# Eight PSUM banks dealt by phase, side work placed, and V in place of Q woven with attention, in a macaron block

**Profile.** How to read it: one execution, slowest core, us unless ns; L and a number is a source line. 1 busy time by engine, 2 the same in 40 slices (tenths; PEclk the granted TensorE clock), 3 DMA queues, 4 the chain that set the end, 5 groups by cost and what they waited for, 6 DMA issues and landing times.

```text
span 2319.9 us, 46040 instructions; the slowest of 8 cores (2311.1 to 2319.9 us)
## 1 busy us (share of the span) xinstructions
PE 1981.9 (85%) x18060; PEld 1612.4 (70%) x18060; DVE 991.1 (43%) x1835; ACT 668.7 (29%) x1820; POOL 528.4 (23%) x535
## 2 busy tenths in 40 slices
PE   2497988879889998778989999769998999978698
PEld 2475876767778876667777787658785776765666
DVE  5545345553542305653461413654263420464612
ACT  3443333332222213322232223423322221332310
POOL 3204001332321301341330400242321230023300
PEclk9898998989999999889999999889999999979899
DMA  4655392032303132031323122130331213201011
GB/s 133 196 145 177 116 283 81 2 109 110 121 30 142 74 145 75 1 109 54 112 90 146 74 79 105 38 107 12 142 109 73 91 56 120 81 20 50 25 74 41
DMA packets 44676, 217.20 MB, mean 94 GB/s; under 512 B 3274, under 2 KB 19886, under 8 KB 34222
## 3 DMA queue, kind: packets, MB, share of 16 engines
q1 hardware_dynamic: 44462, 214.26, 26.2%
HBM read 176.43 MB, written 37.82 MB: 92 GB/s over the span
## 4 chain that ended last, share of the span: by engine, by line
PE 67%; DVE 13%; issue 8%; ACT 5%; DMA 3%; POOL 3%; DVEq 0%; ACTq 0%; POOLq 0%; SPq 0%
PE gp L473 21%; PE gp L475 20%; PE gp L474 20%; DVE M L676 2%; DVE M L686 2%; DVE PT L818 1%; POOL Al L1053 1%; DVE kt L710 1%; DMA stg<-w_O 1%; PE sc L526 1%; DVE mx L790 1%; DMA stg<-w_K 1%; ACT wsl L860 1%; PE tr L543 1%; DVE PT L820 1%
## 5 line engine op out<-in xcount | busy, mean ns | idle before, releaser
L473 PE MATMUL gp<-Ah,wsl 128*128 128x200 bf16 (+2 forms) x4096 | 1148.8, 280 | 178.7 <-POOL Al L1053 129.4
L474 PE MATMUL gp<-Ah,wsl 128*128 128x200 bf16 (+2 forms) x4096 | 1148.8, 280 | 0.0
L475 PE MATMUL gp<-Al,wsl 128*128 128x200 bf16 (+2 forms) x4096 | 1147.9, 280 | 0.0
L473 PEld LDWEIGHTS gp<-Ah,wsl 128*128 128x128 bf16 x4096 | 410.6, 100 | 274.1 <-issue 191.4
L475 PEld LDWEIGHTS gp<-Al,wsl 128*128 128x128 bf16 x4096 | 409.7, 100 | 83.5 <-issue 1.5
L474 PEld LDWEIGHTS gp<-Ah,wsl 128*128 128x128 bf16 x4096 | 409.3, 100 | 82.8 <-issue 3.2
L473 PE MATMUL gp<-Bh,wsl 128*128 128x200 bf16 (+2 forms) x1024 | 286.1, 279 | 37.5 <-ACT kt L926 32.5
L474 PE MATMUL gp<-Bh,wsl 128*128 128x200 bf16 (+2 forms) x1024 | 286.4, 280 | 0.0
L475 PE MATMUL gp<-Bl,wsl 128*128 128x200 bf16 (+2 forms) x1024 | 286.3, 280 | 0.0
L1071 POOL TENSOR_TENSOR M<-M,ri 100x1000 f32<-100x1000 f32 (+1 forms) x42 | 77.3, 1842 | 605.1 <-DVE ri L804 605.1
L710 DVE TENSOR_TENSOR kt<-kt 128x200 f32<-128x200 f32 (+2 forms) x128 | 67.3, 526 | 340.2 <-ACT kt L926 340.2
(11 more groups left out here) (89 smaller groups left out, 2053.0 us busy)
## 6 DMA issues: line engine op xcount, KB each, us to landing
wsl<-sc_fr SPq DMA_DIRECT2D x14, 2048.0 KB, 8.9
wsl<-sc_fk SPq DMA_DIRECT2D x14, 2048.0 KB, 8.7
wsl<-sc_fv SPq DMA_DIRECT2D x14, 2048.0 KB, 8.2
wsl<-sc_K SPq DMA_DIRECT2D x6, 2048.0 KB, 8.6
wsl<-sc_V SPq DMA_DIRECT2D x6, 2048.0 KB, 8.2
wsl<-sc_Q SPq DMA_DIRECT2D x6, 2048.0 KB, 8.7
wsl<-sc_O SPq DMA_DIRECT2D x6, 2048.0 KB, 8.1
sc_fr<-wsl SPq DMA_DIRECT2D x2, 2048.0 KB, 14.1
```

The lines of the kernel that those rows point to most:

```text
L473: t.o.matmul(out, wpart(slot, 0, ci, d0), hi, start=(ci == 0), stop=False)
L474: t.o.matmul(out, wpart(slot, 1, ci, d0), hi, start=False, stop=False)
L475: ins = t.o.matmul(out, wpart(slot, 0, ci, d0), lo, start=False, stop=(ci == NCH - 1))
```

**Starting point.**

- median of 3 runs: 2319.7 us
- lowest run: 2319.52 us
- profiled execution: 2321.43 us, its span 2319.9 us (core 6, the slowest)
- spans of the 8 cores: 2311.1 to 2319.9 us
- TensorE matmuls busy: 1981.9 us, 85%
- VectorE busy: 991.1 us, 43%
- ScalarE busy: 668.7 us, 29%
- GpSimd busy: 528.4 us, 23%
- mean granted TensorE clock: 0.932

**Computes.**

```python
x = x + 0.5 * ffn(layernorm(x), W_r, W_k, W_v, mu_r, mu_k)
x = x + attn(layernorm(x), Wq, bq, Wk, bk, Wv, bv, Wo, bo)
x = x + 0.5 * ffn(layernorm(x), W_r, W_k, W_v, mu_r, mu_k)

def ffn(x, ...):                 # x_prev: x shifted by one position
    xr = mu_r * x + (1 - mu_r) * x_prev
    xk = mu_k * x + (1 - mu_k) * x_prev
    return sigmoid(xr @ W_r.T) * (square(relu(xk @ W_k.T)) @ W_v.T)

def attn(x, ...):                # chunks of 10, left context of 25
    scores = q @ k.T / 8 + mask
    return (softmax(scores) @ v) @ Wo.T + bo
```

**Patch.**

- Outside attention, projections and statistics take turns on all eight banks. In attention they have two, scores two sets of two (four banks), all transposes one, and the product with V one.
- `place` puts side steps at named projection steps instead of spreading them evenly. Statistics stand at one position, the four normalising steps together at the next, then mixes or splits.
- Q and V change places: Q's two halves are projected before attention, V's second half within it.
- In attention, a projection step stands between the two transposes of a unit; V's transposes are one step for each group of four chunks and stand after these. The eight exps of a unit are one step.
- At the start, both sums and statistics of the first half come in another order with the weight splits, and the mixes are woven with the second half's sums. Splits that are queued later follow the projections one by one in all cases.

```diff
-WORDER = ("fr", "fk", "fv", "K", "V", "Q", "O", "fr", "fk", "fv")
+WORDER = ("fr", "fk", "fv", "K", "Q", "V", "O", "fr", "fk", "fv")
...
+    def place(dense, at):
+
+        out = []
+        for n, d in enumerate(dense):
+            out += [d] + at.get(n, [])
+        return out
+
+    def chain(st, nm, mx, first, gap):
+
+        at = {first: list(st), first + 1: list(nm)}
+        for k, m in enumerate(mx):
+            at.setdefault(first + 2 + gap * k, []).append(m)
+        return at
...
     w0, s0 = wsplit(0), sums(0, 0)
-    order = [("xload", 0, 0), ("setup",), ("wstage", 0), ("wstage", 1), ("xload", 0, 1),
+    order = [("xload", 0, 0), ("setup",), ("wstage", 0), ("xload", 0, 1), ("wstage", 1),
              ("wstage", 2), ("wstage", 3)]
-    order += s0[:4] + w0[:1] + s0[4:] + w0[1:2] + stat(0, "f1", 0) + w0[2:]
-    order += norm(0, "f1", 0) + mix(0, "f1", 0)
+    order += s0 + w0[:2] + stat(0, "f1", 0) + w0[2:] + norm(0, "f1", 0)
+    order += weave(mix(0, "f1", 0), sums(0, 1))
     for i in range(NSUP):
         last = i == NSUP - 1
         nblk = len(blocks(i))
         if i == 0:
-            order += weave(proj(0, 0, 0), wsplit(1) + sums(0, 1) + stat(0, "f1", 1) + wsplit(2) + wsplit(3))
-            order += weave(proj(0, 1, 0), norm(0, "f1", 1) + mix(0, "f1", 1), 0, 7)
+            w1, w2, w3 = wsplit(1), wsplit(2), wsplit(3)
+            order += w1[:2]
+            order += place(proj(0, 0, 0) + proj(0, 1, 0),
+                           {0: w1[2:3] + stat(0, "f1", 1), 1: w1[3:], 2: norm(0, "f1", 1), 3: w2[:2], 4: w2[2:],
+                            6: mix(0, "f1", 1)[:1], 8: w3[:2] + mix(0, "f1", 1)[1:2], 9: w3[2:],
+                            10: mix(0, "f1", 1)[2:3], 12: mix(0, "f1", 1)[3:]})
         else:
-            order += weave(proj(i, 0, 0) + proj(i, 1, 0), norm(i, "f1", 1) + mix(i, "f1", 1), 0, 13)
+            order += place(proj(i, 0, 0) + proj(i, 1, 0),
+                           chain([], norm(i, "f1", 1), mix(i, "f1", 1), 0, 2))
         order += proj(i, 0, 1) + proj(i, 1, 1)
         order += proj(i, 2, 0)
-        order += weave(proj(i, 2, 1), stat(i, "at", 0) + norm(i, "at", 0) + split(i, 0))
-        order += weave(proj(i, 3, 0), stat(i, "at", 1) + norm(i, "at", 1) + split(i, 1))
-        order += [("vcarry_in", i)]
-        order += proj(i, 4, 0) + proj(i, 3, 1) + proj(i, 4, 1) + proj(i, 5, 0)
+        order += place(proj(i, 2, 1), chain(stat(i, "at", 0), norm(i, "at", 0), split(i, 0), 1, 0))
+        order += place(proj(i, 3, 0) + proj(i, 4, 0),
+                       chain(stat(i, "at", 1), norm(i, "at", 1), split(i, 1), 1, 1))
+        order += proj(i, 3, 1) + proj(i, 4, 1) + [("vcarry_in", i)] + proj(i, 5, 0)
 
         n = 2 * nblk
-        qb, oa = proj(i, 5, 1), proj(i, 6, 0)
+        vb, oa = proj(i, 5, 1), proj(i, 6, 0)
         for u in range(n + 2):
             dense = []
             if u < 4:
-                dense = [qb.pop(0), qb.pop(0)]
+                dense = [vb.pop(0), vb.pop(0)]
             elif u >= 6:
                 left = n + 2 - u
                 take_n = -(-len(oa) // left)
                 dense = [oa.pop(0) for _ in range(take_n)]
             if u < n:
-                if u % 2 == 0:
-                    order.append(("vt", i, u // 2))
-                order += [("sc", i, u // 2, u % 2), ("ex", i, u // 2, u % 2, 0)]
-                if len(dense) > 1:
-                    order.append(dense.pop(0))
-                order.append(("ex", i, u // 2, u % 2, 1))
+                order += [("sc", i, u // 2, u % 2), ("ex", i, u // 2, u % 2)]
+            if u >= 2:
+                order.append(("pt", i, (u - 2) // 2, u % 2, 0))
+            order += dense[:1]
+            if u >= 2:
+                order.append(("pt", i, (u - 2) // 2, u % 2, 1))
             if 0 <= u - 1 < n:
                 order.append(("rn", i, (u - 1) // 2, (u - 1) % 2))
-            if u >= 2:
-                order.append(("pt", i, (u - 2) // 2, u % 2))
-            order += dense
+            order += dense[1:]
+            if u < n:
+                order.append(("vt", i, u // 2, u % 2))
             if u >= 2:
                 order.append(("pv", i, (u - 2) // 2, u % 2))
-        assert not qb and not oa
+        assert not vb and not oa
         order += [("carry", i)]
-        order += weave(proj(i, 6, 1), stat(i, "f2", 0) + norm(i, "f2", 0) + mix(i, "f2", 0))
+        order += place(proj(i, 6, 1), chain(stat(i, "f2", 0), norm(i, "f2", 0), mix(i, "f2", 0), 0, 1))
         if not last:
             order += [("xload", i + 1, 0), ("xload", i + 1, 1)]
-        order += weave(proj(i, 7, 0) + proj(i, 8, 0), stat(i, "f2", 1) + norm(i, "f2", 1) + mix(i, "f2", 1), 0, 13)
+        order += place(proj(i, 7, 0) + proj(i, 8, 0),
+                       chain(stat(i, "f2", 1), norm(i, "f2", 1), mix(i, "f2", 1), 1, 2))
         order += proj(i, 7, 1)
         if last:
             order += proj(i, 8, 1) + proj(i, 9, 0) + [("ystore", i, 0)] + proj(i, 9, 1)
         else:
-            order += weave(proj(i, 8, 1), sums(i + 1, 0) + stat(i + 1, "f1", 0))
-            order += weave(proj(i, 9, 0), sums(i + 1, 1) + stat(i + 1, "f1", 1))
+            order += weave(proj(i, 8, 1), sums(i + 1, 0))
+            order += weave(proj(i, 9, 0), stat(i + 1, "f1", 0) + sums(i + 1, 1), 1)
             order += [("ystore", i, 0)]
-            order += weave(proj(i, 9, 1), norm(i + 1, "f1", 0) + mix(i + 1, "f1", 0), 0, 7)
+            order += place(proj(i, 9, 1),
+                           {0: norm(i + 1, "f1", 0), 1: mix(i + 1, "f1", 0)[:1], 2: mix(i + 1, "f1", 0)[1:2],
+                            3: stat(i + 1, "f1", 1) + mix(i + 1, "f1", 0)[2:3], 4: mix(i + 1, "f1", 0)[3:]})
         order += [("ystore", i, 1)]
...
+def deal_banks(order):
+
+
+
+
+    bank_of, before, held = {}, {}, {}
+    turn, inside, unit = 0, False, 0
+    for s in order:
+        if s[0] == "sc":
+            inside = True
+            mine = (2 + 2 * (unit % 2), 3 + 2 * (unit % 2))
+            unit += 1
+        elif s[0] in ("vt", "pt"):
+            mine = (6,)
+        elif s[0] == "pv":
+            mine = (7,)
+        elif s[0] == "carry":
+            inside = False
+            continue
+        elif s[0] in ("proj", "stat"):
+            size = 2 if inside else 8
+            mine = tuple((turn + k) % size for k in range(2 if s[0] == "stat" else 1))
+            turn += len(mine)
+        else:
+            continue
+        bank_of[s] = mine
+        before[s] = [held.get(b) for b in mine]
+        for k, b in enumerate(mine):
+            held[b] = (s, k)
+    return bank_of, before
...
-    gp = [nc.alloc_psum_tensor("gp%d" % k, [128, 512], F32) for k in range(3)]
-    scb = [nc.alloc_psum_tensor("sc%d" % k, [128, 512], F32) for k in range(2)]
-    trb = [nc.alloc_psum_tensor("tr%d" % k, [128, 512], F32) for k in range(2)]
-    pvb = nc.alloc_psum_tensor("pvb", [128, 512], F32)
+    ps_ = [nc.alloc_psum_tensor("ps%d" % k, [128, 512], F32) for k in range(8)]
...
         elif kind == "vt":
-            _, i, b = step
+            _, i, b, g = step
             q0, nq = blocks(i)[b]
             nk = nq + LC
             t.wait_ge(*in_d.at("all"))
             t.wait_ge(*car_v.at("vin", i))
-            t.wait_ge(*ev_a.at("v", i, 4, 1 if q0 + nq > HALVES[i][0] else 0, NCH - 1))
-            for g in range(2):
-
-                t.wait_ge(*al_v.before())
-                for c in range(4):
-                    ci = 4 * g + c
-                    ins = t.o.transpose(trb[g][0:nk, c * 128:(c + 1) * 128],
-                                        T[:, ci * TS + q0:ci * TS + q0 + nk], idf[:, :])
-                ins.then_inc(*vt_m.tick(i, b, g))
+            t.wait_ge(*ev_a.at("v", i, 5, 1 if q0 + nq > HALVES[i][0] else 0, NCH - 1))
+            bank_free(t, step)
+            for c in range(4):
+                ci = 4 * g + c
+                ins = t.o.transpose(bank(step)[0:nk, c * 128:(c + 1) * 128],
+                                    T[:, ci * TS + q0:ci * TS + q0 + nk], idf[:, :])
+            ins.then_inc(*vt_m.tick(i, b, g))
...
+            bank_free(t, step, 0)
+            bank_free(t, step, 1)
...
         elif kind == "pt":
-            _, i, b, g = step
+            _, i, b, g, k = step
             q0, nq = blocks(i)[b]
             nk = nq + LC
             u = unit(i, b, g)
             t.wait_ge(*nrm_p.at(i, b, g))
             t.wait_ge(*in_d.at("all"))
-            for k in range(2):
-                t.wait_ge(*al_v.before())
-                for c in range(4):
-                    hd = 4 * k + c
-                    ins = t.o.transpose(trb[k][0:nk, c * 128:c * 128 + nq],
-                                        eb[u % 3][0:nq, hd * 128:hd * 128 + nk], idf[0:nq, 0:nq])
-                ins.then_inc(*pt_m.tick(i, b, g, k))
+            bank_free(t, step)
+            for c in range(4):
+                hd = 4 * k + c
+                ins = t.o.transpose(bank(step)[0:nk, c * 128:c * 128 + nq],
```

(122 more changed lines are left out.)

11 lines of the change are left out of this document (3 added, 8 removed).

**After the run.** The kernel now needs 6.0% less time.

The kernel after takes 2179.7 us, the kernel before 2319.6 in the same comparison: a ratio of 0.940 (95% interval 0.938 to 0.942), 140 us or 6% faster.

A forecast was written before the change was run, and what follows sets the result against it. TensorE was taken as the bound, busy 1982 of 2320 us, with only waits and lost clock to win. 2320 - 125 (waits) - 40 (clock) - 5 (attention) = 2150; predicted 2155 us, range 2100 to 2225.

The forecast's parts named there:

- Boundary waits: Projection stages: of 187 us of TensorE waits (last mix 129.4, fk eviction 32.5, split before K 24.9), about 125 go.
- the chain itself and the start: What remains of the 187 us of waits: the chain of VectorE, ScalarE and GpSimd, and the kernel's start.
- The clock: Matmuls behind boundary waits run at half rate; about 2.5 us on each of some 16 vanishing waits, 40 us won.
- Attention: Attention: hidden waits and eight fewer VectorE evictions per super-block, against one shared transpose bank; net 5 us won.
- The first part: Attention: a projection between the two transposes, and V's transposes ahead of pv, hide part of pv's 37.1 us wait.
- The second set of score banks: Attention: wins little, as no score product waits for exps.
- Normalising in one piece: Outside attention: statistics and normalising first, mix pieces early, with eight banks, to cut the 187 us of waits.
- The sum: Whole kernel: 2320 less 125, 40 and 5 gives 2150 us; 2155 us predicted.
- The main term: Projection stages: two thirds of 187 us of TensorE waits go, about 125 us.

**Why the prediction was right in the main, and where its terms were off.**

**The main cause.** The kernel became 140 us faster because the last piece of each half's side work (mix or split) stands earlier in the step list, and because eight PSUM banks let TensorE go on while that early work holds up the evictions. It takes both: with both undone the kernel took 2322.1 us, with eight banks and the old even spread 2325.3, with the placing and three banks 2269.6, with both 2179.7. TensorE's waits show how they hang together. In the even spread, going from three banks to eight took away the wait for an fk eviction (29.8 us), and the wait for the last mix rose from 135.3 to 175.1 us: TensorE reached the same boundary sooner and stood there. With the placing on three banks 67.6 us of waits for evictions of fr, fk, fv and K appeared, all of which eight banks hide. The boundary is set by the chain of VectorE, ScalarE and GpSimd; more buffers for TensorE do not move it, only an earlier place in those engines' lists does.

**Boundary waits.** Of three waits of TensorE, 187 us together (129.4 for the last mix before an fr, 32.5 for an fk eviction, 24.9 for the split before K), two thirds were forecast to go, 125 us. The step was right and its size too large: 96.2 us are left, 91 less. What is left was named as the chain itself and the start. The wait at the start is 45.1 us now, and a wait of 8.5 to 10.6 us stays at the second ffn's first mix in every super-block (13.9 before in the second one). Another 19 us were won in smaller waits outside attention (61 to 42 us), which the forecast had not counted.

**The clock, forecast at 40 us.** The step was right. The number of matmuls is the same before and after, so TensorE's busy time shows what the clock gave or took: outside attention it fell by 44 us (1621.5 to 1577.5). Inside attention it rose by 13 (360.4 to 373.2), so that 31 were left over the whole span (1981.9 to 1950.7). The price of 2.5 us for each of 16 vanished waits was not measured by itself. The span times what the mean granted clock lacks to 1 fell by more, from 158 us (2319.9 us at 0.932) to 109 (2178.2 at 0.950), since part of the low clock lay in waits, where it costs nothing. It fell although attention's share rose from 54 to 62. The first half's fr and fk of the second super-block show it best: 0.92 before, 1.00 after, with no wait left in it. The Trainium skill, page "TensorE: Matmul & The Clock Gate", section "Terms", puts the penalty of throttled time at about that time multiplied by the share of pulses withheld; the kernels of this case agree, as two attentions with the same 56 us of waits differed by 14 us in length and by 13 in this product.

**Attention, forecast at 5 us won.** This step failed: attention lost 10 us (446 to 456). The forecast set a projection between the two transposes of a unit, and V's transposes ahead of the product with V, against the single transpose bank and the two units without a projection between. The first part held: the 56 transposes behind a projection wait 4.7 us in all for VectorE's copies, and the wait of the product with V fell from 37.1 us to 11.5. What it sized too small are the transposes without a projection before them. The eight second transposes in the units without one wait 18.5 us. The 20 transposes of V that come right behind a transpose of the probabilities wait 30.1 us; they had been counted as a gain alone. The sum of waits in attention hardly moved (80.9 us before, 77.7 after), and the rest of the loss is clock: TensorE was busy 13 us longer for the same work.

With two transpose banks and one set of score banks the kernel took 2137.1 us, 43 less than as changed. With the old order inside attention besides, it took 2119.9 us, another 17 less, about 60 together. The old order was run only with two transpose banks, so what it would do with the single one is not shown. The second set of score banks won nothing, as forecast: scores waited 1.3 us in all with either.

That attention lost only 10 us in spite of this means that something won there, which the prediction did not see. In the kernel before, 30.9 us of the transposes' waits ended with the eviction of the product with V, which empties another bank: the old code waited for all earlier evictions, not for the transpose's own bank. These waits are gone in every kernel with the change. V in place of Q, which takes a VectorE eviction out of each of the eight steps woven in, and the undivided exps are the other parts, and no run told them apart.

**Normalising in one piece.** The prediction counted it among the reasons that the last mix comes earlier. It is none: with normalising spread again and only the last piece at the same step, the kernel took 2176.4 us (ratio 0.938, 0.936 to 0.940, against 0.940, 0.938 to 0.942).

**The sum.** 170 us were summed up as won (2150 us) and 2155 us forecast; 2180 us was measured, and the spans of the two profiled executions differ by 142. Outside attention, idle time of TensorE fell by 108 us (252.4 to 144.7) and busy time by 44, 152 in place of 165. Attention lost 10 in place of winning 5. So of the 28 us too much, 13 lie outside attention and 15 in it. The main term was right in kind; that the sum came this near is in part luck, as 34 us too much for the three waits were made up for by 19 in small waits that nobody had counted and by 4 of clock.

The start was not forecast by itself. The first projection matmul starts at 58.4 us (43.9 before), and the first fv at 163 (170 before): the new start is later by 14 us and then loses less.

**What to carry to other kernels.**

Where an engine waits at a boundary for side work, look at where the last piece of it stands in the other engines' lists, before adding buffers: here the buffers alone moved 30 us of waits to the boundary and won nothing, and were worth 90 us once the piece stood earlier. Where two engines hand one buffer to and fro, look for other work that stands between two uses of it: 56 uses with a projection before them waited 4.7 us together, 28 without one 48.6. Taking one buffer from the transposes and giving two to the scores, which hardly waited, cost 43 us with the order as changed. Let an engine wait for the buffer that it needs and not for all earlier work of the other engine: here 30.9 us of waits hung on that. When two orders have the same sum of waits, read the granted clock of the stretch as well.

**What the runs showed of the hardware that was not expected.**

Waits of the same sum had different prices in clock. In attention, 56.4 us of waits came with 42 us lost to the clock, and 55.5 us with 29. The first are spread over two kinds of transposes and the product with V, none longer than 2.2 us; the second stand mostly before the product with V, up to 3.3 us, with the transposes following one another. The difference lies in the last 20 us of each attention, at a granted clock of 0.91, 0.74, 0.66 and 0.67 with TensorE busy for 51 of the 80 us, and of 1.00, 1.00, 0.91 and 1.00 with it busy for 61. How far it is the number, the place or the length of the waits that matters was not told apart. The Trainium skill names such a case in "TensorE: Matmul & The Clock Gate", section "A second HAM failure mode: psum-queue depth-cycling": short idle times between groups of matmuls that go round the PSUM banks make the clock swing, and throughput falls. The four attentions at 0.85 to 0.95 beside stages at 1.00 agree with it.
